# Re-ordering the first steps of a fused attention and FFN kernel, and moving one tile's statistics to ScalarE

## The diff under test

The first steps' calls are re-ordered on ScalarE, GpSimd and VectorE. The refinement of the roots for tiles 1 and 2 is put between the steps of the weights' row scales. Tile 6's mean and variance are taken by ScalarE: its sums at the end of step 1, its squares in step 2; VectorE copies them in place of its own statistics. In step 3 the first keys are taken before the first logarithm.

```diff
--- before.py
+++ after.py
@@ -753,11 +753,11 @@
                     early_variances(2, 3)
                 if k == 0:
                     weight(0)
+                    guess(1)
                     weight(1)
-                    guess(1)
-                    high(KEY, F[1])
                     for j in range(J):
                         normalise_second(j)
+                    high(KEY, F[1])
                     z_high_first()
                     high(VAL, G[3])
                     log_sum(0)
@@ -781,23 +781,27 @@
                     weight(1)
                     bias_high()
                     log_sum(0)
+                    d_high()
                     take_keys(1)
                     take_value()
+                    log_sum(1)
                     share(0)
-                    d_high()
-                    log_sum(1)
                     normalise(0)
                     normalise(1)
                     share(1)
                     normalise(2)
                     normalise(3)
                     z_high()
+                    early_sums(6)
+                    early_means(6, 5)
                 if k == 2:
                     weight(0)
                     weight(1)
                     take_keys(0)
                     log_sum(0)
                     d_high()
+                    early_squares(6, 6)
+                    early_variances(6, 7)
                     share(0)
                     guess(1)
                     take_keys(1)
@@ -816,8 +820,11 @@
                     normalise(0)
                     normalise(1)
                     weight(1)
+                    if k == 3:
+                        take_keys(0)
                     log_sum(0)
-                    take_keys(0)
+                    if k > 3:
+                        take_keys(0)
                     share(0)
                     take_keys(1)
                     log_sum(1)
@@ -945,8 +952,8 @@
                     weigh_keys()
                     z_low(1)
                     dequantise(0)
+                    d_low(0)
                     attend()
-                    d_low(0)
                     quantise()
                     dequantise()
                 if k == 2:
@@ -1028,16 +1035,19 @@
                         ins = dve.tensor_scalar(w_scaled[ATT][:, h, :], product[:, h, :], row_up[:, ATT, h:h + 1], None, ALU.mult)
                     ins.then_inc(s_scaled[ATT], 1)
 
-            def other_rows():
-
+            def other_rows(s):
+
+                if 1 <= s <= 3:
+                    row_scales(s - 1, slice(KEY, FFN + 1), s_up)
+                if s == 4:
+                    dve.wait_ge(s_up, 1)
+                    dve.tensor_tensor(f_up[:], f_scale[:], row_up[:, FFN].unsqueeze(2).broadcast_to((P, H, NB)), ALU.mult).then_inc(s_f_up, 1)
+                if s > 0:
+                    return
                 dve.wait_ge(s_f_spread, 1)
                 link(dve.tensor_reduce(row_max[:, FFN], F[0][:, 0:P].unsqueeze(1).broadcast_to((P, H, P)), AX_X, ALU.max))
                 dve.wait_ge(s_pool, 3)
                 link(dve.tensor_reduce(row_max[:, KEY:VAL + 1], w_gamma[:, KEY:VAL + 1], AX_X, ALU.max, apply_absolute_value=True))
-                for s in range(3):
-                    row_scales(s, slice(KEY, FFN + 1), s_up)
-                dve.wait_ge(s_up, 1)
-                dve.tensor_tensor(f_up[:], f_scale[:], row_up[:, FFN].unsqueeze(2).broadcast_to((P, H, NB)), ALU.mult).then_inc(s_f_up, 1)
 
             def key_bias():
 
@@ -1100,13 +1110,13 @@
                         return
                     q, r = (t, t) if t is not None else (n + AHEAD, (k + AHEAD) % GROUP)
                     if t is not None or k == 2:
-                        wait(dve, bn_done, J * (q + 1 if q < 2 or q == 8 else q))
+                        wait(dve, bn_done, J * (q + 1 if q < 2 else q - 1 if q == 7 else q))
                     for j in range(J):
                         dve.bn_aggr(mean_var[:, r % GROUP, j, :], bn[:, r % GROUP, j, :]).then_inc(aggr_done, 1)
 
                 def take_early(t):
 
-                    dve.wait_ge(early_stat, 2 * t)
+                    dve.wait_ge(early_stat, 4 if t == 2 else 8)
                     dve.tensor_copy(mean_var[:, t % GROUP], early[:, t]).then_inc(early_taken, 1)
 
                 def radicand(which):
@@ -1115,10 +1125,10 @@
                         c = groups_before(n, k)
                         if which == 0:
                             if k <= 2:
-                                wait(dve, aggr_done, J * {FIRST: 1, -1: 2, 0: 3, 1: 5, 2: 7}[k])
-                                wait(dve, early_taken, min(k + 2, 1))
+                                wait(dve, aggr_done, J * {FIRST: 1, -1: 2, 0: 3, 1: 5, 2: 6}[k])
+                                wait(dve, early_taken, {FIRST: 0, -1: 1, 0: 1, 1: 1, 2: 2}[k])
                             else:
-                                wait(dve, aggr_done, J * (n + AHEAD))
+                                wait(dve, aggr_done, J * (n + AHEAD - 1))
                             wait(dve, lnr_done, c)
                             dve.tensor_scalar(rad[:, 0, lo:hi], mean_var[:, lo:hi, :, 1], LN_EPS, None, ALU.add).then_inc(rad_step, 1)
                         else:
@@ -1161,7 +1171,7 @@
                 def sum_weights(h):
                     if runs(n, 0):
                         if h == 0 and k > 2 and runs(n, AHEAD):
-                            wait(dve, bn_done, J * (n + AHEAD if k > 3 else 8))
+                            wait(dve, bn_done, J * (n + AHEAD - 1 if k > 3 else 7))
                         wait(dve, w_done, 2 * n + 1 + h)
                         wait(dve, share_done, 2 * (n - 2) + 1 + h)
                         dve.tensor_tensor_scan(sums[:, k % 2, h], w[:, k % 2, h], zeros, 0.0, ALU.add, ALU.add).then_inc(sum_done, 1)
@@ -1242,20 +1252,23 @@
                     score_coefs()
                     ffn_scales(1)
                     tile_stats(1)
-                    ffn_scales(2)
-                    other_rows()
                     tile_mean_var(1)
                     take_early(2)
+                    ffn_scales(2)
                     radicand(0)
                     radicand(1)
                     halve()
+                    other_rows(0)
+                    for s in range(3):
+                        other_rows(s + 1)
+                        refine(s, 0)
+                    other_rows(4)
+                    refine(3, 0)
                     key_coefs()
+                    refine(4, 0)
                 if k == 0:
-                    for s in range(4):
-                        refine(s, 1)
                     low(KEY, F[1])
                     sum_weights(0)
-                    refine(4, 1)
                     sum_weights(1)
                     block_max(1)
                     low(VAL, G[3])
@@ -1269,12 +1282,12 @@
                     tile_mean_var(3)
                     radicand(0)
                     radicand(1)
-                    value_coefs()
                     halve()
                     block_max()
                     block_scale(0)
                     for s in range(5):
                         refine(s)
+                    value_coefs()
                     block_scale(1)
                     block_scale(2)
                 if k == 1:
@@ -1299,10 +1312,10 @@
                 if k == 2:
                     finish(0)
                     sum_weights(0)
+                    finish(1)
                     pool_keys(0)
                     subtract_log(0)
                     sum_weights(1)
-                    finish(1)
                     refine(0, 1)
                     subtract_log(1)
                     refine(1, 1)
@@ -1310,10 +1323,9 @@
                     refine(2, 1)
                     pool_keys(1)
                     refine(3, 1)
-                    tile_stats(6)
                     refine(4, 1)
                     tile_stats(7)
-                    tile_mean_var(6)
+                    take_early(6)
                     tile_mean_var(7)
                     radicand(0)
                     radicand(1)
```

## The computation

```python
xn = _layernorm(x)
h = _layer_norm(xn, gamma, beta)
keys = einsum('bsd,ed->bse', h, Wk) + bk
values = einsum('bsd,ed->bse', h, Wv) + bv
key_att = einsum('bsd,ed->bse', keys, Wka) + bka
keys_weight = exp(key_att / sqrt(256))
keys_weight = keys_weight / cumsum(keys_weight, axis=1)
attn = cumsum(keys_weight * keys, axis=1) * values
# FFN: blocks of 32 features, nearest value of an FP6 grid times the block's scale
out = dequantised(xn) @ dequantised(weight).T + bias
x = x + attn + out
```

## Where the time went without the edit

| | |
|---|---|
| time, median of 3 runs | 421.29 us (420.85 to 421.54) |
| the profiled execution: time, span | 420.34 us, 418.6 us |
| PE busy | 393.3 us (94%) |
| DVE busy | 376.0 us (90%) |
| ACT busy | 332.8 us (80%) |
| POOL busy | 379.0 us (91%) |
| chain that ended last: PE | 81% of the span |

### Its profile

The page is one execution under the profiler, slowest core; times in us unless marked ns, Lnnn a source line. Parts: engine busy times, 40 slices in busy tenths (PEclk is TensorE's granted clock), DMA queues, the critical chain, the costliest instruction groups (busy, mean ns, idle before and its releaser), DMA issues.

```text
span 418.6 us, 7826 instructions
## 1 busy us (share of the span) xinstructions
PE 393.3 (94%) x2285; PEld 232.6 (56%) x2285; DVE 376.0 (90%) x799; ACT 332.8 (80%) x538; POOL 379.0 (91%) x212
## 2 busy tenths in 40 slices
PE   4758977999999999999999999999999999999996
PEld 3523543555555566666565566666555556666654
DVE  2898889999999999999999999999999998888675
ACT  2779867888798879888898788889898888887650
POOL 2589679999999999999999999999999999999942
PEclk9998989899999999999999999999999999999999
DMA  8907366877768877877767876877765765766642
GB/s 234 290 15 153 76 143 184 193 158 155 186 168 199 191 180 181 195 156 170 183 164 184 200 184 167 199 179 166 169 169 131 142 151 130 129 146 152 151 102 101
DMA packets 167476, 68.28 MB, mean 163 GB/s; under 512 B 133280, under 2 KB 167456, under 8 KB 167456
## 3 DMA queue, kind: packets, MB, share of 16 engines
q1 hardware_dynamic: 167456, 68.04, 68.9%
HBM read 18.22 MB, written 16.78 MB: 84 GB/s over the span
## 4 chain that ended last, share of the span: by engine, by line
PE 81%; DVE 3%; issue 1%; POOL 1%; ACT 1%; DVEq 0%; POOLq 0%
PE product L456 15%; PE product L457 15%; PE product L458 15%; PE result_bank L495 6%; PE result_bank L475 6%; PE result_bank L474 6%; PE result_bank L476 6%; PE result_bank L468 3%; PE turned L457 3%; PE turned L456 3%; PE turned L458 3%; DVE bn L1096 1%; POOL keys L924 1%; POOL xd L905 0%; ACT keys L652 0%
## 5 line engine op out<-in xcount | busy, mean ns | idle before, releaser
L456 PE MATMUL product<-z_turned,w_hi 128*128 128x512 f16 x320 | 122.5, 383 | 7.6 <-ACT keys L652 2.9
L457 PE MATMUL product<-z_turned,w_hi 128*128 128x512 f16 x320 | 122.5, 383 | 0.0
L458 PE MATMUL product<-z_turned,w_lo 128*128 128x512 f16 x320 | 122.4, 382 | 0.0
L1181 DVE TENSOR_TENSOR_SCAN pooled<-keys,zero_bank 128x512 f32<-128x512 f32 x64 | 76.8, 1201 | 1.3 <-POOL keys L924 1.2
L1167 DVE TENSOR_TENSOR_SCAN sums<-w,zero_bank 128x512 f32<-128x512 f32 x64 | 77.3, 1208 | 0.0
L924 POOL TENSOR_TENSOR keys<-keys,w 128x1024 f32<-128x1024 f32 x32 | 75.7, 2366 | 0.0
L643 ACT ACTIVATE w<-product,att_bias,att_scale 128x512 f32<-128x512 f32 x64 | 49.5, 775 | 28.7 <-PE product L458 28.5
L711 ACT ACTIVATE z<-xs,z_bias,rs 128x256 f32 (+1 forms) x124 | 69.3, 588 | 2.3 <-DVE z_bias L1152 2.3
L475 PE MATMUL result_bank<-w_hi,d_turned 128*128 128x256 f16 x256 | 70.4, 275 | 0.0
L474 PE MATMUL result_bank<-w_hi,d_turned 128*128 128x256 f16 x256 | 70.4, 275 | 0.0
L476 PE MATMUL result_bank<-w_lo,d_turned 128*128 128x256 f16 x256 | 70.3, 275 | 0.0
(11 more groups left out here) (115 smaller groups left out, 652.6 us busy)
## 6 DMA issues: line engine op xcount, KB each, us to landing
xs<-in_L_attn_hidden_states SPq DMA_DIRECT2D x32, 512.0 KB, 4.7
result<-xs SPq DMA_DIRECT2D x31, 512.0 KB, 4.9
d_turned<-d_parts SPq DMA_TRANSPOSE x32, 4.3
result<-xs SPq DMA_DIRECT2D x2, 256.0 KB, 2.2
z_turned<-z_parts SPq DMA_TRANSPOSE x31, 4.3
wka_nat<-in_L_attn_Wka SPq DMA_DIRECT2D x1, 256.0 KB, 2.8
w_nat<-in_L_attn_Wk SPq DMA_DIRECT2D x1, 256.0 KB, 4.7
w_nat<-in_L_ffn_weight SPq DMA_DIRECT2D x1, 256.0 KB, 5.9
```

Source lines behind the costliest of these rows:

```text
L456: pe.matmul(bank[:], w_hi[m][:, f, rows], turned[:, 0, :, f], start=(f == 0), stop=False)
L457: pe.matmul(bank[:], w_hi[m][:, f, rows], turned[:, 1, :, f], start=False, stop=False)
L458: last = pe.matmul(bank[:], w_lo[m][:, f, rows], turned[:, 0, :, f], start=False, stop=(f == H - 1))
L1181: dve.tensor_tensor_scan(pooled[:, j, h], keys[:, j, h], zeros, 0.0, ALU.add, ALU.add).then_inc(pooled_done, 1)
```

## Timing with the edit

Run time stayed within half a per cent, up by 0.5%.

The changed kernel takes 423.27 us (median of 7 runs, 422.58 to 423.82) against 421.29 us before (median of 7). The ratio is 1.005, with a 95% interval of 1.0036 to 1.0065: slower by about 2 us, where 419.7 us and a gain were forecast.

A forecast was written before the change was run, and what follows sets the result against it. The prediction took TensorE to bound the kernel from the fourth step on. Its terms together were to start step 4 1.3 to 1.9 us sooner, so 421.3 - 1.6 = 419.7 us, range 417.6 to 421.4.

The forecast's parts named there:

- the steady part is bound by TensorE: From the fourth step on TensorE works almost without a gap, so only reaching that flow sooner could pay.
- the stops of 2.62 and 2.85 us: TensorE's idle times before tile 1's second feed and step 3's second value product; first removed, second mostly vanishing.
- The forecast of 1.3 to 1.9 us: How much sooner step 4 was to start, a gain that the steady part would keep.
- 1.3 us of slow matmuls: After each long TensorE stop, 512-column matmuls take 0.61 us, so each stop also costs about 1.3 us.
- the re-ordering ahead of step 1: Gives some 0.5 us to the roots but holds up the scales; nets about nothing.
- the roots' gain and the scales' delay: Ahead of step 1: some 0.5 us gained for the roots, the scales held up by an unstated amount.
- ScalarE's statistics delay the shares: Four sums and four squares on ScalarE, about 2.0 and 2.2 us, make the shares 0.5 to 1 us later.
- GpSimd's wait of 1.98 us: GpSimd's idle time, to be taken away by making tile 1's high part before the share.
- the next turned tile lands 2.3 us sooner: With GpSimd's wait gone, the next turned tile lands about 2.3 us earlier, but most of this is lost.
- taking step 3's keys before the logarithm: The keys of step 3 are taken before the logarithm, worth 0.5 us.
- The other side: Added ScalarE work delays shares, scans and attend by 2 us, two cold stretches remain: 422.0 us; slower by over 0.2%: 0.12.

## Afterwards

### Why the prediction was wrong

**The main cause.** GpSimd's attend of step 2 (the product of values and pooled keys) came 2.59 us later: 52.16 us after TensorE began to turn the score weights, against 49.57 us. From there GpSimd works without a gap for 16.7 us up to the end of the attend whose result TensorE turns back in step 4. That turn-back is 1.89 us later, the one of step 5 2.27 us, and from it to the end every kernel takes the same 326.2 us (326.1 in one): 2.3 us in the profiled pair, 2 us by the medians (423.27 against 421.29 us). Two parts of the change made the attend late. With ScalarE's statistics of tile 6 put back on VectorE the time was 1.0014 times that of the kernel before, with the first two steps' order put back 1.0019 times, against 1.005 with everything. With both put back, so that only the orders of steps 1 to 3 remained, it was 0.9973 times, a gain. Their effects don't simply add up: the first steps alone cost 1.0058 times, as much as the whole change. The statistics were not timed alone.

**That the steady part is bound by TensorE, so that what counts is a sooner start of step 4:** this step failed. The steady part itself kept its length, 326.2 us from step 5's turn-back. But its start was not TensorE's to set. In the kernel before, GpSimd ended the attend for step 4's turn-back at 79.87 us; a turn-back that waits begins 0.15 us after its attend, and this one began at 80.52 us. So 0.5 us was all that a sooner TensorE could gain there, and nothing at step 5, where the attend ended at 92.29 us and the turn-back began at 92.43 us.

**That the stops of 2.62 and 2.85 us go:** both did, but they were not worth what they lasted. With only the orders of steps 1 to 3 changed, the first was gone and the second down to 1.65 us, with a new stop of 2.17 us for the next turned tile. Step 4's turn-back came 0.73 us sooner, the 0.5 us and the 0.22 us by which step 2's attend was sooner, and step 5's only these 0.22 us. The forecast of 1.3 to 1.9 us added up the stops of one engine and had no room for this limit. Nor did a stop always cost 1.3 us of slow matmuls on top: with the first steps alone changed, stops of 2.62 and 2.84 us were followed by 512-column matmuls of 0.39 us at a granted clock of 1.00, against 0.61 us at 0.50 in the kernel before.

**That the re-ordering ahead of step 1 nets about nothing:** this step failed too. Those calls alone cost 1.0058 times before. Normalising tile 1 ahead of the copy of the key weights puts that copy 1.4 us later (13.18 against 11.80 us from the turning of the score weights). VectorE waits 1.48 us for it, and behind it stand the first sum scans, the shares and all of ScalarE's row. The prediction counted the roots' gain and the scales' delay but not what is queued behind the copy. The value coefficients had used idle time of VectorE; moved behind the refinement, they stand directly in front of step 1's scans. Put back alone they brought the attend 0.95 us forward and the ratio from 1.005 to 1.0029. This miss by itself doesn't explain the sign: with the first steps as before, the rest of the change still measured 1.0019 (0.9997 to 1.0041), no gain.

**That ScalarE's statistics delay the shares by 0.5 to 1 us:** the mechanism was right, the size too small. With only the first steps undone the first share of step 2 stands at 45.77 us, 1.27 us later than before (44.50). With everything in place it is 2.61 us later, because the first steps' delay comes on top. The work itself was sized well: 1.9 us of sums and 2.3 us of squares, against 2.0 and 2.2. Moving the squares behind the shares brought the attend 1.26 us sooner; the ratio fell from 1.005 to 1.0035, which isn't clear of noise.

**That GpSimd's wait of 1.98 us goes and the next turned tile lands 2.3 us sooner:** failed. The wait in front of the low part was 2.71 us in the changed kernel, and 3.29 us with only the orders of steps 1 to 3. The high part had merely moved from behind the share to behind the first logarithm, which in the changed kernel waits 1.64 us for VectorE's sum scan. What went is the other wait, 1.96 us in front of the attend. GpSimd began tile 3's low part 42.55 us after the turning of the score weights, against 42.53 us before: nothing gained.

**That taking step 3's keys before the logarithm gives 0.5 us:** it gave more. With only the orders of steps 1 to 3 changed, ScalarE took them 1.42 us sooner, though the exponential in front of them was only 0.22 us sooner. What it was worth in time was not tested apart.

**The other side** was put at 422.0 us by 2 us of delay through ScalarE's work. The attend's delay was 2.59 us, and a good part of it came from the first two steps. The outcome is nearer to this side's number than to the forecast, but not by its reason alone.

### What to carry to other kernels

When the steady part is bound by one engine and a second engine is nearly as full, read how long before each hand-over the second was ready: that slack (0.5 us here at step 4, nothing at step 5) caps what removing the first one's stops can bring, and whatever delays the second where its unbroken run begins goes through to the end. In a start-up phase an instruction in an engine's idle time is free, and the same instruction a few places on is not; before moving one, look at what is queued behind it on its own engine. Parts of a re-ordering should be timed apart: here a part that gained 0.3% was bound to two that lost.

### What the runs showed of the hardware

The VectorE addition of two columns (128x2) in the value coefficients took from 0.82 to 1.92 us in the eight kernels, where others of its size take 0.15 to 0.17 us. It ended each time within 0.03 us of a GpSimd instruction's end. In the changed kernel, and then with the coefficients put back (one fence for each kernel):

```profile
40.70 2.13 POOL L924 TENSOR_TENSOR z_parts<-z,z_parts 128x1024 f16<-128x1024 f32 x1 [1.20 <-ACT z_parts L599]
...
41.00 0.17 DVE L1154 TENSOR_TENSOR zero_bank<-zero_bank,rs_guess 128x8 f32<-128x8 f32 x1
...
41.97 0.88 DVE L1084 TENSOR_TENSOR zero_bank<-b_col,w_beta_sum 128x2 f32<-128x2 f32 x1
```

```profile
36.94 2.35 POOL L931 TENSOR_TENSOR keys<-keys,w 128x1024 f32<-128x1024 f32 x1
37.40 1.92 DVE L1084 TENSOR_TENSOR zero_bank<-b_col,w_beta_sum 128x2 f32<-128x2 f32 x1 [0.59 <-ACT w_beta L609]
```

The GpSimd instructions end at 42.83 and 39.29 us, the additions at 42.85 and 39.32 us. So about 0.7 us of what the moved coefficients cost looks like a wait for GpSimd, and no idle time shows it, since the instruction counts as busy. The Trainium skill, "GPSIMD Engine Reference", section 1, Specifications, says that GpSimd's SBUF interfaces are shared with VectorE, with contention for VectorE instructions in a two-port mode or with two SBUF inputs. The traces agree in part. This addition reads both its operands from SBUF. But so does the multiplication at 41.00 us, and it took 0.17 us in the midst of the same GpSimd instruction. Which of VectorE's instructions are held up the runs don't show, and an isolated test was not run.

TensorE's clock in the start-up phase differed between runs. Before, the value product from 31.9 to 35.0 us had a granted clock of 0.50 and the stretch from 36.3 to 39.0 us had 1.00. With only the orders of steps 1 to 3 changed, where steps -1 and 0 are the same, the value product ran at full clock, a wait of 2.93 us followed, and the stretch from 36.5 to 39.0 us had 0.62: after three matmuls of 0.38 to 0.45 us, eight took 0.56 to 0.63 us. These are the levels 2.4 and 1.2 GHz. ScalarE's second exponential of step 1 came at 42.29 us in that run and at 40.41 us before. So part of what step 1 shows in a single trace may belong to the run and not to the order of the calls.
